# A graph network kernel: the order of TensorE's work in the relation stage, the degree ring, the setup chain, the group lists and the lag of layer 0

## What was changed

In the relation stage TensorE's step starts with the selection for step t-1, then turns the types of step t, then sums step t-3; before, the sum stood first. The degree stage has a ring of four one-hot tiles and accumulators instead of two. In setup, two pairs of VectorE operations become one operation each. Two of the three gathers of the group lists move from the start of layer 0 to the degree stage. In layer 0 each step behind the first sums (turning, hidden product, result product, copies out) follows with a lag one step shorter.

```diff
@@ setup
                             c(dve.tensor_reduce(mean[:, :], X3[:, n, :], AX.X, ALU.add))
-                            c(dve.tensor_scalar(mean[:, :], mean[:, :], 1.0 / C, None, ALU.mult))
-                            dve.tensor_tensor(Y3[:, n, :], X3[:, n, :], spread(mean[:, :], BP, CH * COLS, C),
-                                              ALU.subtract).then_inc(s_cen, 1)
+                            dve.scalar_tensor_tensor(out=Y3[:, n, :], in0=spread(mean[:, :], BP, CH * COLS, C),
+                                                     scalar=-1.0 / C, in1=X3[:, n, :], op0=ALU.mult, op1=ALU.add
+                                                     ).then_inc(s_cen, 1)
...
                         for j in range(COLS):
-                            dve.tensor_scalar(mask[:, j, :, :], dc[:, :, :], float(j), None, ALU.is_equal
-                                              ).then_inc(s_mask, 1)
-                            dve.wait_ge(s_mask, j + 1)
-                            c(dve.tensor_tensor(scal[:, :, WC + j:WC + G * COLS:COLS].rearrange("p b g -> p g b"),
-                                                mask[:, j, :, :], w[:, :, :], ALU.mult))
+                            c(dve.scalar_tensor_tensor(out=scal[:, :, WC + j:WC + G * COLS:COLS].rearrange("p b g -> p g b"),
+                                                       in0=dc[:, :, :], scalar=float(j), in1=w[:, :, :],
+                                                       op0=ALU.is_equal, op1=ALU.mult))
@@ degree
-            RING = 2
+            RING = 4
...
                         pool.memset(scal[:, :, DI:DI + 2 * COLS], 0.0).then_inc(s_clear, 1)
+                        for tile, tab in ((lanes_room[0], dst_tab), (lanes_room[1], src_tab)):
+                            pool.indirect_dma_start(
+                                out=tile[0:GROUPS, :], out_offset=None, in_=tab.rearrange("(a e) -> a e", a=1),
+                                in_offset=bass.IndirectOffsetOnAxis(ap=begin_i[0:GROUPS, NQ:NQ + 1], axis=1)
+                                ).then_inc(s_gl, 16)
@@ layer 0
-                        for tile, tab in ((lanes_i[0], dst_tab), (lanes_i[1], src_tab), (lanes_w, w_tab)):
+                        for tile, tab in ((lanes_w, w_tab),):
...
-                            b = t.back(5)
+                            b = t.back(4)
                             if b.has():
                                 dve.wait_ge(s_z, b.n + 1)
@@ relation, TensorE
                     def step(t):
-                        if t.back(3).has():
-                            sums(t.back(3))
-                        if t.has():
-                            n = tiles_of(t)[2]
-                            if t.from_(2):
-                                hold(pe, s_tc, t.n - 1)
-                            lo, hi, n = tiles_of(t)
-                            pe.matmul(p_t[0:R, t.par, 0:n * P], pick[:, bass.ds(t.round, 1)].broadcast_to([GROUPS, R]),
-                                      types_h[:, lo * P:hi * P], start=True, stop=True).then_inc(s_tt, 1)
                         b = t.back(1)
                         if b.has():
                             n = tiles_of(b)[2]
...
                             mm.then_inc(s_w, 1)
+                        if t.has():
+                            n = tiles_of(t)[2]
+                            if t.from_(2):
+                                hold(pe, s_tc, t.n - 1)
+                            lo, hi, n = tiles_of(t)
+                            pe.matmul(p_t[0:R, t.par, 0:n * P], pick[:, bass.ds(t.round, 1)].broadcast_to([GROUPS, R]),
+                                      types_h[:, lo * P:hi * P], start=True, stop=True).then_inc(s_tt, 1)
+                        if t.back(3).has():
+                            sums(t.back(3))
```

More of the change, by code:

```diff
@@ L244, in build @@
         TINY = float(np.finfo(np.float32).tiny)
+        src_group = sb("src_of_group_slot", [P, GROUPS, GT], I32)
+        slot_d = sb("dst_of_group_slot", [P, GROUPS, GT])
+        slot_w = sb("weight_of_group_slot", [P, GROUPS, GT])
+        listed = ExitStack()
+        lanes_room = [sb("group_lanes_" + k, [P, ROOM], I32, listed) for k in ("dst", "src")]
+        s_gl = sem("group_lanes_gathered")
         with ExitStack() as both_phases:
@@ L280, in build @@
                 dc = t("dc", [P, G, NB])
-                mask = t("mask", [P, COLS, G, NB], BF16)
                 mean = t("mean", [BP, CH * COLS])
@@ L330, in build @@
                 s_slot = sem("su_slot_values_ready")
-                s_mask = sem("su_column_masks_ready")
                 TAILS = 4 * 2 + 1
@@ L667, in empty @@
                             act.copy(deg_parts[:, bass.ds(b.n * GB, GB), :].rearrange("p b k -> p (b k)"),
-                                     acc[0:BP, b.par, 0:GB * 3 * COLS]).then_inc(s_fin, 1)
+                                     acc[0:BP, b.slot, 0:GB * 3 * COLS]).then_inc(s_fin, 1)
                         def root_of(h):
@@ L693, in onehot @@
                             dve.tensor_tensor(
-                                oh[:, b.par, :, :], nodes_h[:, :].rearrange("p (a n) -> p a n", a=1)
+                                oh[:, b.slot, :, :], nodes_h[:, :].rearrange("p (a n) -> p a n", a=1)
                                 .broadcast_to([P, GB * G, BP]),
@@ L751, in step @@
                                 for g in range(G):
-                                    mm = pe.matmul(acc[0:BP, b.par, u * 3 * COLS:(u + 1) * 3 * COLS],
-                                                   oh[:, b.par, u * G + g, :],
+                                    mm = pe.matmul(acc[0:BP, b.slot, u * 3 * COLS:(u + 1) * 3 * COLS],
+                                                   oh[:, b.slot, u * G + g, :],
                                                    cut[:, bass.ds(b.n * GB + u, 1), g, :, :]
@@ L1073, in chunks @@
             return ap[:, 0:COLS * P].rearrange("f (c p) -> f c p", c=COLS)[:, :, 0:BP]
-        src_group = sb("src_of_group_slot", [P, GROUPS, GT], I32)
-        slot_d = sb("dst_of_group_slot", [P, GROUPS, GT])
-        slot_w = sb("weight_of_group_slot", [P, GROUPS, GT])
         def first_layer(name):
@@ L1120, in first_layer @@
                 s_st = [sem(f"{name}_stored{u}", ph) for u in range(UNROLL)]
-                lanes_room = [sb(name + "_lanes_" + k, [P, ROOM], I32, ph) for k in ("dst", "src")]
                 lanes_i = [tile[0:GROUPS, :] for tile in lanes_room]
@@ L1128, in first_layer @@
                 fit_all = sb(name + "_fit_all", [P, 1], F32, ph)
-                s_gl = sem(name + "_group_lanes_gathered")
                 s_gf = sem(name + "_group_lanes_float", ph)
@@ L1139, in first_layer @@
                 FREE = 2 * P
-                FIT_BLOCK = 12
+                FIT_BLOCK = 13
                 def list_part(k):
@@ L1231, in step @@
                                 dve.tensor_copy(post[:, b.slot, 0:CUT * H], p_z[0:BP, 0, 0:CUT * H]).then_inc(s_y[0], 1)
-                        run_steps(dve, step, drain=5, head=4 * UNROLL)
+                        run_steps(dve, step, drain=4, head=4 * UNROLL)
                     @block.tensor
@@ L1245, in step @@
                             b = t.back(2)
+                            if b.has():
+                                hold(pe, s_tc, b.n + 1)
+                                if b.from_(1):
+                                    hold(pe, s_act, b.n)
+                                for c in range(COLS):
+                                    mm = pe.matmul(p_hid[:, c * P:c * P + BP], W0x[:, c * H:(c + 1) * H],
+                                                   sumT[:, b.par, :], start=True, stop=True)
+                                mm.then_inc(s_hid, 1)
+                            b = t.back(1)
                             if b.has():
@@ L1273, in step @@
                             if b.has():
[L1274 to L1282, removed]
                                 hold(pe, s_act, b.n + 1)
@@ L1291, in step @@
                                 mm.then_inc(s_z, 1)
-                        run_steps(pe, step, drain=4, head=4 * UNROLL)
+                        run_steps(pe, step, drain=3, head=4 * UNROLL)
                     @block.scalar
@@ L1322, in step @@
                             b = t.back(2)
+                            if b.has():
+                                hold(act, s_hid, b.n + 1)
+                                if b.from_(2):
+                                    hold(act, s_z, b.n - 1)
+                                act.activation(hidT[:, b.par, :, :], chunks(p_hid), ACT.Relu).then_inc(s_act, 1)
+                            b = t.back(1)
                             if b.has():
@@ L1337, in step @@
                                 act.copy(sumT[:, b.par, :], p_t[0:BC + COLS, b.par, 0:BP]).then_inc(s_tc, 1)
[L1338 to L1343, removed]
                         for b in range(3):
@@ L1346, in _ @@
                         stage(Step(0, 0))
```

(3 more changed lines are left out.)

## What the kernel has to compute

```python
h = relu(layernorm(x))
# four GCN layers 16 -> 128 -> 128 -> 128 -> 16 on h, then
x = x + gcn(h)
# where each layer is
deg  = segment_sum(w, dst) + 2.0               # self loop of weight 2
norm = dinv[src] * w * dinv[dst]
y    = segment_sum(norm * (x @ W)[src], dst) + b
# relation layer
h = relu(layernorm(x))
W_rel = (w_comp @ V).reshape(90, 16, 16)
e   = concat([h[src] @ Ws.T, edge_attr @ Ws.T, h[dst] @ Ws.T], 1) @ Wa.T
msg = einsum('ei,eio->eo', h[src], W_rel[rel_type]) * e
x   = x + segment_sum(msg, dst)
```

## The kernel as it stood

| what | value |
|---|---|
| time, median of 3 runs | 3278.03 us |
| profiled execution's own time, its span | 3275.6 us, 3273.8 us |
| PE busy over the span | 2616.6 us (80%) |
| DVE busy | 1985.3 us (61%) |
| ACT busy | 1423.2 us (43%) |
| POOL busy | 2222.9 us (68%) |
| 0 to 260 us: scaling of the means, L471, x10 | 2.0 us |
| 0 to 260 us: column masks, L546, x5, and the products with them, L549, x5 | 2.0 us and 5.3 us |
| 260 to 600 us (layer 0): gathers L1001, x271, busy and idle before | 258.3 us and 82.6 us |
| 260 to 600 us: matmuls L1242, idle before | 42.8 us |
| 2900 to 3100 us (relation): PE, DVE, ACT, POOL busy | 174.85, 158.28, 171.25, 144.02 us |

### One profiled run, no edit

The page is one execution under the profiler, slowest core; times in us unless marked ns, Lnnn a source line. Parts: engine busy times, 40 slices in busy tenths (PEclk is TensorE's granted clock), DMA queues, the critical chain, the costliest instruction groups (busy, mean ns, idle before and its releaser), DMA issues. The chain is left out here.

```text
span 3273.8 us, 74997 instructions
## 1 busy us (share of the span) xinstructions
PE 2616.6 (80%) x17637; PEld 2409.5 (74%) x17637; DVE 1985.3 (61%) x4543; ACT 1423.2 (43%) x4289; POOL 2222.9 (68%) x2347
## 2 busy tenths in 40 slices
PE   1438888888799999997999999666665558888888
PEld 0438888888699999997999998665555546666666
DVE  8956555555576566654444444455555547777777
ACT  2104444444222222222222222355555538888887
POOL 1017777777577777766777777677777747777775
PEclk9999999999899999998999999755555559999999
DMA  6123333333587777875555555211111111111111
GB/s 110 26 62 79 93 93 89 93 93 93 161 235 220 222 226 224 223 207 144 148 148 151 149 150 145 74 20 19 19 19 19 19 18 17 18 18 17 18 19 17
DMA packets 281699, 320.67 MB, mean 98 GB/s; under 512 B 161994, under 2 KB 184365, under 8 KB 281581
## 3 DMA queue, kind: packets, MB, share of 16 engines
q1 hardware_dynamic: 180951, 191.04, 21.3%
q0 software_dynamic: 75120, 76.93, 12.9%
q10 hardware_dynamic: 25574, 52.09, 4.2%
HBM read 190.71 MB, written 129.92 MB: 98 GB/s over the span
## 5 line engine op out<-in xcount | busy, mean ns | idle before, releaser
L1001 POOL DMA_INDIRECT l_rows<-t,l_idx x960 | 914.0, 952 | 335.1 <-issue 268.2
L1472 DVE TENSOR_SCALAR l_oh<-l_nodes_by_column,l_scalars 127x365 f32<-127x365 f32 (+2 forms) x960 | 506.9, 583 | 546.4 <-PE l_p_sum L1524 539.3
L1524 PE MATMUL l_p_sum<-l_oh,l_rows 128*128 128x219 f32 (+5 forms) x3840 | 683.4, 327 | 46.6 <-DMA l_rows<-t,l_idx 29.4
L1524 PEld LDWEIGHTS l_p_sum<-l_oh,l_rows 128*128 128x128 f32 x3840 | 617.4, 192 | 104.4 <-issue 67.5
L1562 ACT ACTIVATE l_hiddenT<-l_p_sum 128x375 f32<-128x375 f32 (+1 forms) x640 | 241.5, 429 | 806.4 <-PE l_p_sum L1524 796.4
L1001 POOL DMA_INDIRECT l_rows<-y_narrow,l_idx x480 | 457.9, 954 | 146.3 <-issue 131.7
L1885 POOL DMA_INDIRECT rl_rows<-h_and_dot,rl_idx x440 | 415.2, 944 | 161.3 <-issue 110.1
L1754 PE MATMUL l_acc<-l_rowx,l_oh 128*125 128x80 f32 x1520 | 329.5, 417 | 239.8 <-DVE l_rowx L1678 213.3
L1634 POOL DMA_INDIRECT l_rows<-y_narrow,l_idx x440 | 417.2, 948 | 148.5 <-issue 133.8
L1754 PEld LDWEIGHTS l_acc<-l_rowx,l_oh 128*125 128x125 f32 x1520 | 322.2, 331 | 247.0 <-issue 247.0
L1534 PE MATMUL l_p_z<-W,l_hiddenT 128*125 128x128 f32 (+1 forms) x3200 | 393.7, 264 | 0.2
(11 more groups left out here) (225 smaller groups left out, 3701.4 us busy)
## 6 DMA issues: line engine op xcount, KB each, us to landing
l_own<-t SPq DMA_DIRECT2D x320, 280.0 KB
t<-l_post SPq DMA_DIRECT2D x160, 280.0 KB
t<-l_post ACTq DMA_DIRECT2D x160, 280.0 KB
l_rows<-t,l_idx POOLq DMA_INDIRECT x960
l_rows<-y_narrow,l_idx POOLq DMA_INDIRECT x920, 2.3
l_own<-t SPq DMA_DIRECT2D x320, 32.5 KB
rl_rows<-h_and_dot,rl_idx POOLq DMA_INDIRECT x440, 2.3
h_and_dot<-l_h SPq DMA_DIRECT2D x40, 166.0 KB
```

The lines of the kernel that those rows point to most:

```text
L1001: pool.indirect_dma_start(out=rows[:, b.slot, g, :], out_offset=None, in_=tab, in_offset=bass.IndirectOffsetOnAxis(ap=idx[:, b.slot, g:g + ...
L1472: ins = dve.tensor_scalar(hot(b.par, g, 0, LIVE), nodes_cp[0:LIVE, :, lo // COLS:hi // COLS], sc[0:LIVE, b.slot, D0 + g:D0 + g + 1], sc[0: ...
L1524: mm = pe.matmul(sum_bank(b.par, k, lo // COLS, hi // COLS), rows[:, b.slot, g, :], hot(b.par, g)[:, first:last, :], start=False, stop=g = ...
```

## Measured

The edit cost 3.9% of the run time.

| | before | after |
|---|---|---|
| time, median | 3277.53 us (3276.02 to 3280.02, 4 runs) | 3404.41 us (3391.54 to 3418.21, 4 runs) |
| ratio to before, 95% interval | 1 | 1.0387 (1.0346 to 1.0429) |
| profiled execution's own time, its span | 3275.6 us, 3273.8 us | 3391.54 us, 3389.7 us |
| mean granted clock of the span | 0.892 | 0.874 |
| last matmul of the degree stage starts | 206.6 us | 195.8 us |

The change makes the kernel 3.9% slower. The stages ahead of the relation stage give 16.0 us, the relation stage costs 131.9 us, and the difference, 115.9 us, is that of the two spans. The profiled execution is the shortest of the four of after; the others are up to 27 us longer.

The account below looks back on a forecast made before the run. GpSimd's gathers (13.7 of 14.08 us a round) were taken to limit any relation-stage gain, with late sums lengthening rounds. Relation stage +58 us, other stages -18, sum +40, less a little for slack: 3314 us, 8 in 10 between 3278 and 3340.

Parts of the forecast that it names:

- the late sum: Relation stage: on every second step VectorE reads the accumulator ahead of its messages, about 3.5 us after the previous ones, not 2.0.
- The direction and the mechanism: Whole kernel slower, chance 0.81: relation stage loses VectorE's 126.5 us wait for selected matrices but reads sums late, +58 us.
- going round the loop I get 15.3 to 15.9 us a round: Relation stage: each of 40 rounds takes that instead of 14.08 us, so +50 to +70 us, say +58.
- delays of about 1.5 and 1.1 to 1.7 us: Relation stage: VectorE's two reads of sums per round come later by these amounts, partly replacing its old wait for matrices.
- The bound by GpSimd: Relation stage: gathers need 13.7 us of each 14.08 us round, so no order wins more than about 14 us in all.
- The degree stage: Degree stage: VectorE's one-hots bound it; a ring of four removes most of the 10.8 us wait for TensorE, -9 us.
- The setup chain: Setup: VectorE loses ten small scalings and five masks, -4 us.
- Layer 0 and the group lists: Layer 0, at GpSimd's pace: two gathers fewer ahead (1.25 us each), one step less to drain, -5 us, an estimate.
- The three small terms: Degree stage -9 us, setup chain -4 us and layer 0 -5 us, together -18 us.
- The range: Whole kernel: 8 in 10 that the time lies between 3278 and 3340 us, around 3314 us.

## Afterwards

### Why the prediction was wrong: the late sum was counted, the half clock was not

The kernel became slower because TensorE, in the relation stage, now does the selection and the turning of the types before the sum of three steps back, and every second one of these sums is read by VectorE ahead of its next messages. With the new order alone in the kernel before, the time went from 3277.06 to 3411.53 us; with the old order put back in the changed kernel it was 3262.98 us. The cost has two parts of nearly the same size, to be seen in the length of a round (four steps; the stage has 40 rounds). With useless matmuls put into TensorE's new idle times the clock stayed full, and a round took 15.75 us instead of the 14.08 us before: 40 x 1.67 = 67 us for the late sums. The changed kernel's rounds take 17.13 us, with 3.4 us of it at half clock, and seven of them 20.26 us, with 10.2 us at half clock: 40 x 1.38 + 7 x 3.13 = 77 us for the half clock, of which 9 x 1.59 = 14 us were there before. 67 + 77 - 14 = 130 us, and the two traces differ by 131.9 us in this stage.

- **The direction and the mechanism.** I forecast slower, with VectorE's wait moving from the matrices to the sums. It did: the wait for matrices fell from 126.5 to 21.3 us, the one for sums rose from 1.1 to 233.7 us. With VectorE reading the sums one step later, and TensorE's new order kept, this wait went down to 32.4 us and the kernel to 3250.95 us, which shows that this wait, with the gaps that it leaves on TensorE, carries the whole loss.
- **The step that failed: "going round the loop I get 15.3 to 15.9 us a round".** That is the loop at full clock, and there it holds (15.75 us with the idle times filled). But the changed kernel does not run at full clock, and a half clock was put at nothing in the sum. I took TensorE's durations from rows where the clock was 1.00 and put them into an order that leaves TensorE idle twice a round for 1.6 us. In each round a stretch then ran at 0.50, a sum of ten matmuls took 3.03 instead of 1.62 us, and the round was 17.13 us. The term was forecast as +50 to +70 us, +58 in the sum; it measured +132 us. The trace before had a warning: every fourth or fifth round of it was 15.67 instead of 14.08 us, with one such stretch. I looked at the mean clock of the stage, 0.97, and passed over it.
- **Some luck in the part that held.** For the two reads of a round I had put delays of about 1.5 and 1.1 to 1.7 us, 2.6 to 3.2 us together, and let some of it replace the old wait without working out how much. With the idle times filled, so at full clock, VectorE waited 161.0 us for the sums, 4.0 us a round, and its wait for the matrices was down from 126.5 to 21.0 us, 2.6 us a round. Both terms were larger than in my sum, and since one is taken from the other the round still came out inside 15.3 to 15.9 us.
- **The bound by GpSimd.** The forecast said that no order could win more than some 14 us, as gathers need 13.7 us a round. With the wait taken away the rounds went to 14.04 us, where the selection waits 55.3 us for ScalarE's types. The bound was a bound, but it was not what was met first.
- **The degree stage.** Forecast -9 us; from the first to the last matmul of the stage it went from 108.3 to 100.5 us, -7.8 us, and the wait for TensorE from 10.8 to 3.3 us.
- **The setup chain.** Forecast -4 us; the first matmul of the degree stage starts at 95.3 instead of 98.3 us, -3.0 us.
- **Layer 0 and the group lists.** Forecast -5 us. The first result product of layer 0 starts at 241.7 instead of 259.2 us, 17.5 us earlier, of which 10.8 us come from the stages ahead; the last one starts 16.3 us earlier. So this part is worth 5 to 7 us, all of it won at its start, while the pace in between stays that of GpSimd's gathers. The three small terms together were forecast as -18 us; the relation stage starts 16.0 us earlier, and with the old order put back the kernel took 14 us less than before.
- **The range.** The measured 3404.41 us lies 64 us above its upper end. The range was drawn round the loop at full clock and had nothing in it for a clock that depends on the order.

### What to carry to other kernels

When an engine's work is reordered, list all that its results release, not only the wait that is to go: here the matrices came early, and the sum that stood last became the new gate of the same loop, through a read that sits between two steps of VectorE's message chain. Moving that read one step later is a change of two numbers, and with it the kernel took 3250.95 us with the new order, 12 us less than with the old order put back (3262.98 us). And when a forecast puts new gaps into a loop where TensorE is otherwise nearly always busy, price the loop twice, once with the durations at full clock and once with one stretch at half clock, and look for rounds in the old trace where that already happens.

### What the runs showed of the hardware that was not expected

The granted clock followed the order of the work. With idle times of 1.6 us twice in a round of 17 us (TensorE busy 164.63 of 200 us) every round had a stretch at 0.50, 1.2 GHz. The kernel before, with idle times of 0.46 and 1.33 us in a round (busy 174.85 of 200 us), had such a stretch in 9 of 39 rounds. With useless matmuls in the idle times of the changed kernel no round had one, and none with VectorE's read moved a step later. What in the pattern of gaps decides was not tried. A stretch lasted 3.4 us, but for one of 6.8 us in each of the seven longest rounds. The price of one of 3.4 us was 1.38 us where the loop waits for the sums (17.13 against 15.75 us) and 1.59 us in the loop before (15.67 against 14.08 us). The seven rounds of 20.26 us had 6.8 us more at half clock than those of 17.13 us and took 3.13 us longer, so 1.56 us for each 3.4 us: the price went with the time at half clock.
